# A transformer block with an expert layer on one core: the preparation before the attention is rearranged

### What does this kernel compute?

```python
x = L0_attn_hidden_states                        # (4, 1024, 128)
mod = (_silu(L0_c) @ L0_wmod).reshape(4, 6, 1, -1)
sa, ca, ga, sb, cb, gb = (mod[:, 0], mod[:, 1], mod[:, 2], mod[:, 3], mod[:, 4], mod[:, 5])
ga = (2 * (ga >= 0) - 1) * jnp.maximum(jnp.abs(ga), 0.25)      # gb likewise
h = _layernorm(x, axis=-1) * (1 + ca) + sa
# attention
qkv = h @ Wqkv.T + bqkv                          # 16 heads of 8; the first 2 features of q, k rotated
logits = jnp.einsum('bhqd,bhkd->bhqk', q, k) * scale
probs = jax.nn.softmax(logits + causal_mask, axis=-1)
L = jnp.eye(s) - jnp.tril(probs, -1)
rhs = jnp.diagonal(probs, axis1=-2, axis2=-1)[..., None] * v
A = solve_triangular(L, rhs, lower=True)
x = x + ga * (A.transpose(0, 2, 1, 3).reshape(b, s, 128) @ Wd.T + bd)
# expert layer on the modulated norm of x: top 8 of 64 sums of key scores, 2048 experts, and a gated MLP
h = _layernorm(x, axis=-1) * (1 + cb) + sb
x = x + gb * _L0_ffn_ref(h, Wq, keys, down_embed, up_embed, Wg, Wu, Wd)
```

### What does the change do?

The loads are in two groups. Eight loads (the condition, the identity and mask columns of the constants, the attention weights, the modulation weights, two bias rows, and the first sequence) have the semaphore `w_first` and come first in SyncE's queue; all else stays in `w_in`. On `w_first`, TensorE turns the first four weight tiles and forms the modulation, and VectorE does the statistics of batch 0, the weight copies and the first normalisation; `w_in` is waited for behind these. The fills of `kall` by GpSimd are gone: GpSimd fills a tile `onesk` of two partitions, and two DMAs copy it to the two rows of each half. The loops over batches are unrolled. V has pb[3]; its bias is added by three bf16 parts, each a matmul of one row and 512 columns, ahead of the fp32 matmuls. Q's projection of batch b+1 stands ahead of the diagonal logits of batch b, which go to pb[0]; K's projection may begin when VectorE's first two rotation operations have read the banks. Q and K stores have semaphores by pair of batches, and the first loads of pair 0 are issued between the Q and K stores of batch 2, those of pair 1 after the last stores. Small VectorE operations that don't depend on each other no longer wait for one another.

TensorE's order in one batch, before: V with its bias rows (L753, L754), Q, K, the turn of the next batch, the diagonal.

The diff, cut:

```diff
+            def ld(dst, src, group="w_in"):
+                sp.dma_start(dst, src).then_inc(s[group], 16)
+                setup_in[group] += 1
+            with nc.allow_non_contiguous_dma(reason="512 elements"):
+                ld(cT[:, :], cc.rearrange("b k -> k b"), "w_first")
+            ld(cst[:, 0:C_COS], cst_in[:, 0:C_COS], "w_first")
+            ld(wnat[:, 0:3, :], wqkv.rearrange("(t p) d -> p t d", p=P), "w_first")
+            ld(wnat[:, 3, :], wd, "w_first")
+            ld(wm, wmod, "w_first")
+            ld(wrow[:, :], bqkv.rearrange("(a n) -> a n", a=1), "w_first")
+            ld(bdrow[:, 0, :], bd.rearrange("(a n) -> a n", a=1), "w_first")
+            ld(xin[:, 0, :, :], x[0].rearrange("(i p) d -> p i d", p=P), "w_first")
...
+            ld(cst[:, C_COS:C_ALL], cst_in[:, C_COS:C_ALL])
+            for b in range(1, B):
                 ld(xin[:, b, :, :], x[b].rearrange("(i p) d -> p i d", p=P))
+            sp.wait_ge(s["c_ready"], 2)
+            for hh in range(2):
+                sp.dma_start(kall[64 * hh + KR:64 * hh + KR + 2, :, :, :].rearrange("p b g n -> p (b g) n"),
+                             onesk[:, :].unsqueeze(1).broadcast_to([2, B * G2, S])).then_inc(s["k1_ld"], 16)
...
+            def load_pair(pr):
+                sp.wait_ge(s[parts_st[0][pr]], 16 * 24)
+                load_qa(pr)
+                sp.wait_ge(s[parts_st[1][pr]], 16 * 24)
+                for bb in range(2):
+                    b = batch(pr, bb)
+                    for hh in range(2):
+                        sp.dma_start(kall[64 * hh:64 * hh + KR, b, :, 0:P], ks_d[b, hh, :, :, 0:P]).then_inc(s[ka_ld[pr]], 16)
...
+            for b in range(B):
                 for qk, dst, order in ((0, qs_d, (0, 0, 1, 1, 0, 2)), (1, ks_d, (0, 1, 0, 1, 2, 0))):
                     sp.wait_ge(s["parts"], 2 * b + qk + 1)
...
-                                         qkp[64 * hh:64 * hh + 64, qk, part, :]).then_inc(s["parts_st"], 16)
-            sp.wait_ge(s["parts_st"], 16 * 24 * B + 16)
-            sp.wait_ge(s["pool_c"], 1)
-
...
+                                         qkp[64 * hh:64 * hh + 64, qk, part, :]).then_inc(s[parts_st[qk][b // 2]], 16)
+                    if (b, qk) == (2, 0):
+                        sp.wait_ge(s["c_ready"], 5)
+                        load_pair(0)
+            load_pair(1)
...
             nc.gpsimd.memset(ones1[:, :], 1.0).then_inc(s["c_ready"], 1)
+            nc.gpsimd.memset(onesk[:, :], 1.0).then_inc(s["c_ready"], 1)
...
-            for hh in range(2):
-                g.wait_ge(s["c_ready"], 4 + hh)
-                nc.gpsimd.memset(kall[64 * hh + 32:64 * hh + 64, :, :, :], 1.0).then_inc(s["c_ready"], 1)
-            g.wait_ge(s["c_ready"], 6)
-            g.sem_inc(s["pool_c"], 1)
...
+            deviations(0)
+            a.wait_ge(s["w_in"], 16 * setup_in["w_in"])
+            for n in range(1, (24 + NCH) // 4):
+                weights_turned(n)
+            a.wait_ge(s["c_ready"], 5)
+            turned(0)
+            for b in range(B):
+                if b + 1 < B:
                     deviations(b + 1)
...
+                values(b)
+                if b + 1 < B:
                     turned(b + 1)
...
+                diagonal_logits(b)
...
+            pe.wait_ge(s["w_first"], 16 * setup_in["w_first"])
...
+            turn_weights(0)
             pe.wait_ge(s["scb"], 1)
-            pe.wait_ge(s["wt_sb"], (24 + NCH) // 4)
+            pe.wait_ge(s["wt_sb"], 1)
...
+            pe.wait_ge(s["w_in"], 16 * setup_in["w_in"])
+            for n in range(1, (24 + NCH) // 4):
...
                 pe.wait_ge(s["h_ready"], b + 1)
+                if b >= 2:
+                    pe.wait_ge(s["ld_sb"], b - 1)
                 for t in range(NI):
...
+            def project(b, qk):
+
+                if qk == 0:
+                    pe.wait_ge(s["hT_sb"], b + 1)
+                if b or qk:
+                    pe.wait_ge(s["rope"], 2 * (2 * b + qk))
+                for w in range(2):
+                    for half in range(2):
...
+            def values(b):
+                if b:
+                    pe.wait_ge(s["v_sb"], b)
+                else:
+                    pe.wait_ge(s["bcol_sb"], 1)
+                for half in range(2):
+                    for part in range(3):
+                        mm(pb[3][:, half * 512:(half + 1) * 512], onesb[0:1, :], wvp[0:1, part, :, :].rearrange("a t d -> a (t d)"), start=part == 0, stop=False, skip_group_check=True)
                 for t in range(NI):
-                    mm(pb[0][:, t * P:(t + 1) * P], hT[:, t * P:(t + 1) * P], wT[:, 2, :], start=True, stop=False)
...
+                    last = mm(pb[3][:, t * P:(t + 1) * P], hT[:, t * P:(t + 1) * P], wT[:, 2, :], start=False, stop=True, skip_group_check=True)
...
+                if b:
+                    pe.wait_ge(s["ld_sb"], b)
...
+                    last = mm(pb[0][:, t * H:(t + 1) * H], prod[:, t * P:(t + 1) * P], cst[:, C_BONES:C_BONES + H], start=True, stop=True)
                 last.then_inc(s["ld_ps"], 1)
-                pe.wait_ge(s["ld_sb"], b + 1)
             turn(0)
-            with pe.Fori(0, B - 1) as b:
-                project(b, True)
-            project(B - 1, False)
+            project(0, 0)
+            for b in range(B):
+                values(b)
+                project(b, 1)
+                if b + 1 < B:
+                    turn(b + 1)
+                    project(b + 1, 0)
+                diagonal_logits(b)
+            pe.wait_ge(s["ld_sb"], B)
+            pe.wait_ge(s["rope"], 4 * B)
+
...
+                        pe.wait_ge(s["k1_ld"], 32)
+                    if s_ < 2:
+                        pe.wait_ge(s[ka_ld[s_]], 16 * 4)
...
+            after(V.memset(onesb[:, :], 1.0))
+            v.wait_ge(s["silu_c"], 1)
+            V.tensor_copy(scb[:, :, :], sc[:, :].unsqueeze(2).broadcast_to([P, B, P])).then_inc(s["scb"], 1)
+            statistics(0)
...
             for part in range(3):
+                after(V.tensor_copy(wvp[:, part, :, :], vrow[part % 2].unsqueeze(1).broadcast_to([1, 4, D])))
                 lk(V.tensor_copy(bdp[:, part, :], bdrow[:, part % 2, :]))
                 if part < 2:
+                    after(V.tensor_tensor(vrow[(part + 1) % 2], vrow[part % 2], wvp[:, part, 0, :], ALU.subtract))
...
+            normalise(0)
+            after(V.tensor_copy(identb[:, :], ident))
+            after(V.tensor_copy(maskb[:, :], cst[:, C_MASK:C_MASK + P]))
...
+            v.sem_inc(s["bcol_sb"], 1)
+            v.wait_ge(s["w_in"], 16 * setup_in["w_in"])
+            v.wait_ge(s["c_ready"], 5)
+            v.wait_ge(s["dT_st"], 16)
+            for b in range(B):
+                if b + 1 < B:
+                    statistics(b + 1)
...
-                    if qk == 0:
-
-                        v.wait_ge(s["parts_st"], 16 * 24 * b + 16)
-
+                    if b:
+
...
                     v.wait_ge(s["parts"], 2 * b + qk + 1)
+                if b:
+
+                    v.wait_ge(s["ld_ps"], b)
```

More of the change, by code:

```diff
@@ L567, in _, with weights_turned @@
         def _(a):
[L568 removed]
+            a.wait_ge(s["w_first"], 16 * setup_in["w_first"])
             nc.scalar.activation(sc[:, :], cT[:, :], ACT.Silu).then_inc(s["silu_c"], 1)
[L570 removed]
+            def weights_turned(n):
                 a.wait_ge(s["wt_ps"], n + 1)
@@ L747, in turn @@
                 last.then_inc(s["hT_ps"], 1)
-            def project(b, more):
-                pe.wait_ge(s["hT_sb"], b + 1)
+            def project(b, qk):
[5 more added lines that the diff above has]
+                    for half in range(2):
+                        last = mm(pb[1 + w][:, half * 512:(half + 1) * 512], wp[:, 2 * qk + w, :], hT[:, half * 512:(half + 1) * 512], start=True, stop=True)
+                last.then_inc(s["proj"], 1)
```

185 lines of the change are left out of this document (71 added, 114 removed).

### Where does the old version spend its time?

How to read it: one execution, slowest core, us unless ns; L and a number is a source line. 1 busy time by engine, 2 the same in 40 slices (tenths; PEclk the granted TensorE clock), 3 DMA queues, 4 the chain that set the end, 5 groups by cost and what they waited for, 6 DMA issues and landing times.

```text
span 2288.1 us, 50184 instructions
## 1 busy us (share of the span) xinstructions
PE 1580.4 (69%) x21896; PEld 1072.0 (47%) x21896; DVE 1683.4 (74%) x3733; ACT 547.5 (24%) x787; POOL 217.9 (10%) x138
## 2 busy tenths in 40 slices
PE   1466435656667776767877869766877868778785
PEld 1244224434434544544544536544555746556455
DVE  5664347778886786687677695478889888898986
ACT  1100011222222232332333345313212122121220
POOL 9100011111111111010001011000000000000000
PEclk8576555556655565575565576567978879789797
DMA  4034472222221122021020210300000000000000
GB/s 130 0 69 96 100 132 54 54 54 55 55 51 31 36 54 48 9 55 47 9 48 27 29 48 27 97 1 1 6 1 6 2 5 6 1 6 1 6 6 6
DMA packets 130220, 84.02 MB, mean 37 GB/s; under 512 B 100690, under 2 KB 118100, under 8 KB 125524
## 3 DMA queue, kind: packets, MB, share of 16 engines
q1 hardware_dynamic: 130004, 80.85, 15.7%
HBM read 31.54 MB, written 49.28 MB: 35 GB/s over the span
## 4 chain that ended last, share of the span: by engine, by line
DVE 48%; PE 33%; issue 11%; POOL 2%; SPq 2%; DMA 2%; ACT 1%; DVEq 0%; ACTq 0%; POOLq 0%
DVE mraw L1175 9%; DVE zb L1223 7%; DVE tb L1218 7%; PE pb L954 4%; PE pb L979 3%; DVE r L1360 3%; PE pb L968 3%; PE pb L849 3%; PE pb L761 2%; PE pb L800 2%; PE pb L869 2%; DVE iv L1287 2%; DVE hoty L1356 2%; PE pb L879 2%; POOL cst L544 2%
## 5 line engine op out<-in xcount | busy, mean ns | idle before, releaser
L1175 DVE TENSOR_REDUCE mraw<-pb 128x2 f32<-128x1024 f32 (+3 forms) x304 | 354.1, 1165 | 163.0 <-PE pb L805 119.0
L800 PE MATMUL pb<-kall,qa 48*128 48x512 bf16 (+3 forms) x768 | 163.5, 464 | 245.7 <-DVE mraw L1175 196.3
L615 ACT ACTIVATE et<-pb 128x1024 f32<-128x1024 f32 x224 | 228.5, 1024 | 308.8 <-PE pb L816 307.1
L1218 DVE TENSOR_TENSOR tb<-cst,zb 128x31 f32<-128x31 f32 (+15 forms) x496 | 196.5, 396 | 64.4 <-POOL cst L544 51.8
L1223 DVE TENSOR_TENSOR zb<-zb,tb 128x31 f32<-128x31 f32 (+15 forms) x496 | 196.2, 396 | 13.5
L849 PE MATMUL pb<-et,a_all 128*9 128x128 f32 x3584 | 200.5, 362 | 2.6 <-ACT et L615 1.9
L800 PEld LDWEIGHTS pb<-kall,qa 48*128 48x128 bf16 x768 | 37.8, 109 | 307.6 <-DVE mraw L1175 247.1
L968 PE MATMUL pb<-r,hoty 128*128 128x64 bf16 x3072 | 124.4, 208 | 64.7 <-DVE r L1360 53.3
L816 PE MATMUL pb<-qm,kall 50*128 50x128 bf16 x2304 | 156.6, 278 | 0.7 <-ACT ed L615 0.7
L968 PEld LDWEIGHTS pb<-r,hoty 128*128 128x128 bf16 x3072 | 119.1, 108 | 75.6 <-DVE r L1360 56.2
L979 PE MATMUL pb<-up_s,su 128*128 128x128 f32 x1024 | 133.7, 287 | 0.0
(11 more groups left out here) (185 smaller groups left out, 2409.8 us busy)
## 6 DMA issues: line engine op xcount, KB each, us to landing
ed_d<-ed SPq DMA_DIRECT2D x32, 1024.0 KB, 4.5
cst<-ed_d SPq DMA_DIRECT2D x128, 64.0 KB, 5.0
qs_d<-qkp SPq DMA_DIRECT2D x48, 128.0 KB, 2.2
ks_d<-qkp SPq DMA_DIRECT2D x48, 128.0 KB, 2.3
qa<-qs_d SPq DMA_DIRECT2D x64, 96.0 KB, 2.7
kall<-ks_d SPq DMA_DIRECT2D x8, 672.0 KB, 21.4
xin<-L_attn_hidden_states SPq DMA_DIRECT2D x4, 512.0 KB
out<-xs SPq DMA_DIRECT2D x8, 256.0 KB, 2.2
```

Source lines behind the costliest of these rows:

```text
L615: nc.scalar.activation(dst, src, ACT.Exp, scale=SCALE).then_inc(s["exp_done"], 1)
L800: last = mm(place, qa[64 * hh:64 * hh + KR, par, bb, g0 + m, :], kall[64 * hh:64 * hh + KR, batch(s_, bb), g0 + m, c0:c0 + w], start=True, ...
L1175: V.reduce_max(mraw[:, bb, :, g0:g0 + count, c0 // 512], pb[0][:, :].rearrange("p (e n) -> p e n", e=2)[:, :, 0:count * w].rearrange("p e ...
L1218: V.tensor_tensor(tb[:, 0:u, 0:w], xb[:, par, j:j + 1, u:].broadcast_to([P, u, w]), zb[:, 0:u, j:j + 1].broadcast_to([P, u, w]), ALU.mult) ...
```

### How long did it take before?

| | |
|---|---|
| median of 3 runs | 2304.28 us (2298.74 to 2307.9) |
| profiled execution | 2289.93 us |
| its span, first to last instruction | 2288.1 us |
| mean granted TensorE clock | 0.686 of 2.4 GHz |
| busy: PE, DVE, ACT, POOL | 1580.4, 1683.4, 547.5, 217.9 us |
| DMA over the span | 84.02 MB, mean 37 GB/s |

### What happened to the run time?

Faster: a run takes 5.4% less time than it did.

The changed kernel takes 2177.86 us (median of 4 executions, 2171.47 to 2178.73), the kernel before, on the same chip, 2301.51 (4 executions, 2297.42 to 2307.9): a ratio of 0.9456 with a 95% interval of 0.9429 to 0.9483, 123.6 us less. The profiled execution took 2178.26 us, its span is 2176.2. A second profile of the changed kernel shows how far single steps spread. One execution of one variant (experiment 6) took 2455.71 us at a granted clock of 0.527, where its others have 0.689 or 0.690; it is left out of that variant's ratio.

A forecast was written before the change was run, and what follows sets the result against it. No single engine was taken as the bound, but a chain of waits (48% VectorE, 33% TensorE). Gains of 62.7, 6.7, 42.7 and 7.1 sum to 119.2 us; from the median 2304.28 this gave 2185, range 2163 to 2212.

The forecast's parts named there:

- the likeliest case: Whole preparation: lock gone, start hidden behind loads, batch period 27 us instead of 41; 2185 us, chance 0.50.
- the lock: Start: VectorE locked out while GpSimd's two kall memsets run, about 27.4 us each; removing the memsets ends it.
- the fast-array rival: Batches: TensorE stays at 2.4 GHz, VectorE's 24 to 26 us are the period, SyncE's issues end the last; 2171, chance 0.18.
- first turn of batch 0: Start: TensorE turns batch 0 at 35.3 us instead of 98.03, 62.7 us gained.
- turn to product, batch 0: Batch 0, from its turn to the rotation's end: 30.3 us instead of 37.0, 6.7 gained.
- three periods: Intervals between batch products: 80.3 us in all instead of 122.98, 42.7 gained.
- last product to large key loads: End of SyncE's queue: large key loads start 12.9 us after the last product's start instead of 20.05, 7.1 gained.
- the second load group, which still lands at 23.4, since the bytes are the same: Start: remaining loads all in at 23.4 us, hiding the modulation and first normalisation.
- that rival: Start: the first load group does not land ahead, turn at 43.7, 8.4 us lost; 2193, chance 0.08.
- what is late next is TensorE's row diagonal, V, K: Batches: this TensorE sequence, 17.5 of the 27 us period, is the next bound.
- those two rivals: Batch periods stay at 41 us, 2228, chance 0.06; late stage loses its granted clock, about 2316, chance 0.03.
- the prediction's last sign of being wrong: End of preparation: the forecast is wrong if large key loads to solve grows beyond 52.5 us.

The follow-up runs named there:

- experiment 6: Changed kernel with VectorE's wait for dT's store moved from the statistics of batch 1 to the first write of qkp: ratio 0.9418 to the kernel before.
- experiment 1: Changed kernel with GpSimd filling the key ones in kall by memset again, the two DMAs of ones gone: 2215.62 us.
- experiment 11: Changed kernel with the load of the condition moved from the head to the end of the first load group: 2180.17 us in one execution.
- experiment 12: Changed kernel with the two DMAs of the ones issued behind dT's store instead of ahead of it: 2167.37 us in one execution.
- experiment 2: Changed kernel with TensorE, ScalarE and VectorE waiting for the second load group right behind the first: 2185.91 us.
- experiment 3: Changed kernel with V's bias again as an fp32 one-row matmul behind each of the eight V matmuls: 2193.51 us.
- experiment 5: Changed kernel with pair 0's first query and key loads behind the last stores, as before: 2172.31 us.
- experiment 7: Changed kernel with the large key loads in two, keys 256 to 1023 loaded behind the reload of step 0's exponentials: 2154.95 us.
- experiment 4: Changed kernel with the diagonal matmuls ahead of the next batch's Q projection instead of behind it: 2177.78 us.

### Why the prediction came out as it did

The time was forecast at 2185 and is 2177.86. What the likeliest case planned came about (the lock is gone, the start hides behind the loads, the hand-offs overlap), but what bounds two of the three periods is what the fast-array rival named. The solve comes 6.1 us earlier than the 211.3 of the sum, since one term was mis-sized. That the total is so close is partly luck: the terms are off by -3.2, 1.1, 10.5, -1.9 and -0.5 us, which cancel in part, and by the profiles alone the time is on the other side of the forecast, 2178.26 against 2170.7. Term by term, to the solve's start, from the two first profiles:

| term | forecast gain | measured gain |
|---|---|---|
| first turn of batch 0 | 62.7 | 98.03 - 38.50 = 59.5 |
| turn to product, batch 0 | 6.7 | 37.0 - 29.17 = 7.8 |
| three periods | 42.7 | 122.98 - 69.78 = 53.2 |
| last product to large key loads | 7.1 | 20.05 - 14.82 = 5.2 |
| large key loads to solve | 0 | 52.5 - 52.9 = -0.5 |
| sum | 119.2 | 125.3 |

**The start.** The lock and its end are shown by experiment 1. The step that failed is "the second load group, which still lands at 23.4, since the bytes are the same": it is in at 25.2 to 26.3 in ten profiles (23.35 and 23.79 for all loads in the two of before). Bytes alone did not set it. The loads start slower: in the first 5 us they run at 94 and 93 GB/s in the two profiles, at 207 and 205 in those of before, and these 565 KB are 1.7 us at 340 GB/s. Neither the load of the condition (experiment 11: 126 GB/s, and in at 25.30) nor the ones (experiment 12: 97, and 25.18) explains it, and the cause stays open. The first group is in at 8.7 to 10.0 instead of 8, and that is hidden, as said; a first group that gains nothing costs 7.9 at the turn (experiment 2), near the 8.4 of that rival.

**Batch 0.** Two errors that cancel. The wait for dT's store, which "hides", costs 4.9 us of VectorE, since the store landed in 6.2 us instead of 3.9 and came 3.2 later (experiment 6); V takes 3.44 us instead of 8.4 and Q's projection 3.70, so that TensorE is done before VectorE.

**The periods.** This is the mis-sized term. I took V's eight fp32 matmuls at 0.72 us apart, but those rows had a bias row between every two. Without them the eight take 3.78 us at most, and 2.05 or 2.97 where the clock is higher. The level that I took for V was right in the first interval (a granted clock of 0.50, as with the rows in experiment 3), the spacing was not. The bf16 bias cost 1.46 or 2.74, near its bounds of 1.3 and 2.6. V is then 6.5 instead of 8.4 and K, at a granted clock of 1.00, 3.7 instead of 5.4; K is ready before VectorE has done the first rotation, and VectorE's 23.4 us, a wait of 1.66 for ScalarE's root and the small gaps between its instructions are the period: 25.6. So "what is late next is TensorE's row diagonal, V, K" was wrong for two of the three intervals. It was right for the third, where VectorE has no next batch to normalise and TensorE's row ends 11.8 us into the cycle instead of 18.7: 19.7 us instead of 26.7, seven of the ten us by which the term was too small. Experiment 3 puts the 0.72 spacing back, and all three periods are set by TensorE.

**The rivals.** Measured times lie between the forecast and the fast-array rival (2171): two intervals are bound as that rival said, and SyncE's issues end the last batch as it said, but the granted clock is 0.73 to 0.82, a mixture of 1.2 and 2.4 GHz. The Trainium skill, "TensorE: Matmul & The Clock Gate", section on HAM oscillation, says that idle gaps make the array fall back. The rows here bear that out only in part: the clock rose, from 0.67, 0.62 and 0.58 in the three periods before, to 0.73 with TensorE at 20.60 of 25.6 us, yet was 0.66 in experiment 3 with 26.73 of 30.4. The periods did not stay at 41, and the late stage kept its 0.81, so those two rivals are out.

**The end of the queue.** 14.8 us instead of 12.9. The prediction let K's last stores issue at the last product's start; they issue 1.85 later (139.30), because the loads of pair 0 and the stores of batch 2 and 3 fill the queue without a gap from 117.85. That the early attention matmul (142.76) is hidden is shown by experiment 5, where it comes 9.7 us later and the solve 1.5 to 2.9. From the large key loads to the solve it is 52.9 and 51.5 us in the two profiles, so the prediction's last sign of being wrong (beyond 52.5) is touched by no more than these two differ.

**The base.** By the medians the gain is 123.6 us, close to the 125.3 at the solve. By the profiles it is less: 2289.93 - 2178.26 = 111.7, and 115.6 in the second pair. The stage behind the solve, whose instructions are the same, has 1957.6 and 1958.1 us in the two profiles of before, 1971.0 and 1968.7 after, and 1961.0 to 1975.9 over all twelve profiles with the changed preparation. From the first solve to the reload of the eighth step's exponentials (L493 before, L505 after) it is 415.0 and 419.5 us before, 425.4 and 424.1 after: 4.6 to 10.4 us of the difference are there by then. But the kernel of experiment 12 has 415.7, and 1961.0 in all, so it is not shown that the change makes that stage dearer. The medians do not show it either: the two profiled executions of the kernel before (2289.93, 2288.41) are shorter than every timed one on record (2293.64 and more). What makes the difference is not settled.

### What carries over to other kernels?

Price a matmul from a row in which its neighbours are the ones it will have: the spacing of a mixed sequence is not the cost of either kind. When a cycle is overlapped, add up each engine's busy time per period before naming the next bound, and do the last turn by itself, since it lacks the work for a next one. A queue that ends a stage deserves the same look as its engines: ordering the loads by who needs them next gave 22.9 us more by the medians, with a few lines (experiment 7). And compare two kernels by distances inside their profiles before comparing their ends: experiment 4 loses 8.9 us in the batches and shows 3.1 at the solve.

### What did the runs show of the hardware?

- Eight fp32 rows of one partition between eight fp32 matmuls take V's matmuls from 3.78 to 11.55 us at the same granted clock of 0.50, about as much for a row as for two full matmuls without rows; as bf16 parts of 512 columns ahead of them the bias takes 2.74. The K projection behind the rows took 6.26 us against 3.70, at 0.58 against 1.00.
- While a memset of GpSimd runs, VectorE's statistics start and end as usual (1.62 us), but a TENSOR_SCALAR of 8 columns is held as a copy is (25.12 us).
- Eight key loads of 96 KB issue in 5.25 us, eight of 672 KB in 13.99 to 15.51, and the four query loads behind these in 13.21 to 16.72, where the same four take 2.59 with nothing large ahead of them (117.85): SyncE's issue takes longer behind large transfers.
- One and the same store of 1 MB landed 3.9 to 6.3 us after its issue, over 14 profiles.
